# Attention scores in three fp32r passes on split keys and queries, instead of one fp32 matmul

**Profiler page.** The page is one execution under the profiler, slowest core; times in us unless marked ns, Lnnn a source line. Parts: engine busy times, 40 slices in busy tenths (PEclk is TensorE's granted clock), DMA queues, the critical chain, the costliest instruction groups (busy, mean ns, idle before and its releaser), DMA issues.

```text
span 1494.9 us, 27083 instructions
## 1 busy us (share of the span) xinstructions
PE 1474.0 (99%) x8062; PEld 1237.1 (83%) x8062; DVE 908.6 (61%) x2211; ACT 701.8 (47%) x1556; POOL 539.7 (36%) x567
## 2 busy tenths in 40 slices
PE   9999999999999999999989999999999999999998
PEld 6788888787888888888878888888888888888886
DVE  6898989948666666666566666666663321113753
ACT  5677777746544444444445444444443211113420
POOL 0677776644444444443333444444440000000000
PEclk9999999999999999999999999999999999999999
DMA  7344344598766666667877888887653543330001
GB/s 266 95 116 135 110 141 129 152 324 249 210 198 198 196 195 194 196 197 197 234 224 212 219 217 217 214 213 211 193 166 99 168 129 92 88 107 1 0 0 57
DMA packets 269706, 245.19 MB, mean 164 GB/s; under 512 B 38082, under 2 KB 237010, under 8 KB 266130
## 3 DMA queue, kind: packets, MB, share of 16 engines
q1 hardware_dynamic: 236946, 145.81, 34.5%
q0 software_dynamic: 30912, 88.45, 20.7%
q10 hardware_dynamic: 1728, 9.44, 1.7%
HBM read 210.59 MB, written 27.26 MB: 159 GB/s over the span
## 4 chain that ended last, share of the span: by engine, by line
PE 91%; DVE 4%; issue 2%; ACT 1%; DMA 1%; POOL 0%; ACTq 0%; DVEq 0%; POOLq 0%
PE o_ps L755 15%; PE sc L726 8%; PE pt_ps L735 7%; PE sc L725 7%; PE mm L693 4%; PE mm L697 4%; PE mm L694 4%; PE out_ps L774 4%; PE out_ps L773 4%; PE out_ps L772 4%; PE o_ps L761 4%; PE bank L843 3%; PE bank L847 3%; PE bank L839 3%; PE bank L853 3%; PE tn L709 2%
## 5 line engine op out<-in xcount | busy, mean ns | idle before, releaser
L1041 ACT ACTIVATE probs<-probs,rows 128x544 f32<-128x544 f32 x256 | 191.9, 750 | 248.9 <-DVE rows L1281 243.8
L755 PEld LDWEIGHTS o_ps<-pT,vc 128*128 128x128 f32 x2048 | 267.4, 192 | 39.1 <-ACT pT L1048 18.4
L755 PE MATMUL o_ps<-pT,vc 128*128 128x128 f32 x2048 | 273.5, 277 | 9.9 <-ACT pT L1048 9.4
L1673 POOL DMA_INDIRECT vc<-in_vcache,vrow x256 | 252.8, 987 | 78.2 <-issue 78.2
L1281 DVE CUSTOM_DVE_ANT_0 probs<-sc,mask 128x544 f32<-128x544 f32 x256 | 185.2, 723 | 140.0 <-PE sc L726 138.0
L1048 ACT COPY pT<-pt_ps 128x512 f32<-128x512 f32 x256 | 149.5, 584 | 148.4 <-PE pt_ps L735 147.9
L1671 POOL DMA_DIRECT2D vown<-v_d x64 | 48.0, 750 | 392.3 <-PE o_ps L761 392.3
L726 PE MATMUL sc<-kc,q 128*128 128x288 f32 x512 | 166.4, 407 | 0.0
L693 PE MATMUL mm<-w_hi,xt_lo 128*128 128x512 f32 x384 | 158.6, 413 | 1.5 <-ACT w_hi L999 1.3
L1651 POOL TENSOR_TENSOR rstd<-var,halfs 128x4 f32<-128x4 f32 x80 | 116.9, 1462 | 107.2 <-DVE var L1241 107.2
L735 PE MATMUL pt_ps<-ident,probs 128*128 128x128 f32 x1024 | 155.0, 274 | 0.0
(11 more groups left out here) (176 smaller groups left out, 2479.7 us busy)
## 6 DMA issues: line engine op xcount, KB each, us to landing
kc<-in_kcache SPq DMA_DIRECT2D x1024, 64.0 KB
q_d<-stage SPq DMA_DIRECT2D x64, 256.0 KB, 2.4
q<-q_d POOLq DMA_DIRECT2D x64, 256.0 KB, 4.5
w_raw<-in_wqkv SPq DMA_DIRECT2D x11, 1024.0 KB, 5.8
wo_raw<-in_wo ACTq DMA_DIRECT2D x8, 1024.0 KB, 7.6
w_f<-in_w_gu SPq DMA_DIRECT2D x11, 512.0 KB, 3.9
b_gu<-in_b_gu SPq DMA_DIRECT2D x32, 172.0 KB, 5.2
a_gu_raw<-b_gu SPq DMA_DIRECT2D x10, 512.0 KB, 5.2
```

What stands on the lines that cost most here:

```text
L755: last = nc.tensor.matmul(o_ps[:, u % 2, g * P:(g + 1) * P], vc[u % 2][:, c, D * g:D * g + D], pT[:, n % 2, c * P:(c + 1) * P], start=(g = ...
L1041: nc.scalar.activation(probs[:, n % 2, 0:KEYS], probs[:, n % 2, 0:KEYS], ACT.Exp, bias=minv[:, n % 2:n % 2 + 1], scale=-1.0, accum_out=psu ...
L1673: nc.gpsimd.indirect_dma_start(out=vc[u % 2][:, i, :], out_offset=None, in_=t["vcache"], in_offset=bass.IndirectOffsetOnAxis(ap=vrow[:, u, ...
```

**Timings so far.**

- time, median of 3 runs: 1495.32 us (1494.94 to 1495.77)
- the profiled execution's own time: 1496.76 us
- its span: 1494.9 us
- TensorE busy: 1474.0 us (99%)
- VectorE busy: 908.6 us (61%)
- ScalarE busy: 701.8 us (47%)
- GpSimd busy: 539.7 us (36%)
- mean granted TensorE clock: 0.997 of full speed

**Reference program.**

```python
q = _rope(_rmsnorm(einsum('bsd,ed->bse', x, Wq)), pos)
k = _rope(_rmsnorm(einsum('bsd,ed->bse', x, Wk)), pos)
...
k_all = concatenate([k_cache[block_table], k], axis=1)    # 512 + 32 keys
v_all = concatenate([v_cache[block_table], v], axis=1)
scores = einsum('bqhd,bkhd->bhqk', q, k_all) * SCALE
scores = where(valid, scores, -1e+30)
probs = softmax(scores, axis=-1)
o = einsum('bhqk,bkhd->bqhd', probs, v_all)
x = x + einsum('bse,de->bsd', o, Wo)
```

**Change tried.** The fp32 score matmuls become three fp32r passes. ScalarE rounds the keys of a pair to fp32r (k_hi, three buffers) and the queries of a unit (q_hi); VectorE subtracts to get k_lo and q_lo; TensorE sums q_lo k_hi, q_hi k_hi and q_hi k_lo in PSUM. The keys are split three pairs ahead and the queries a unit ahead. The scaling of the 32 own probabilities of a pair moves from VectorE to ScalarE. The wo loads of the second half are issued two pairs later and all wo splits run two pairs later (`h + 8` becomes `h + 10`). The angle computations of the start are begun one pass sooner. The last group of the b_gu adapters is loaded after all scores, since its room holds k_hi and q_hi until then.

```diff
@@ -93,6 +93,8 @@
 TURN_BANKS = 3
 STAGES = 4
 K_BUFS = 3
+KH_BUFS = 3
+PRE_GROUPS = GROUPS - 1
 TURN_LAG = 3
 READ_LAG = 4
 X_AHEAD = 3
...
@@ -124,17 +126,17 @@
 
 
 WO_GROUP = 4
+OUT_LAG = PAIRS + 3
 
 
 def wo_load_slot(half, j):
-    return TILES * PAIRS * half + (WO_GROUP * j + 5 if half else 0)
+    return TILES * PAIRS * half + (WO_GROUP * j + WO_GROUP + OUT_LAG - PAIRS if half else 0)
 
 
 def wo_split_slot(half, h):
-    return TILES * PAIRS * half + h + 8
-
-
-OUT_LAG = PAIRS + 3
+    return TILES * PAIRS * half + h + WO_GROUP + OUT_LAG - PAIRS + 3
+
+
 
 
 def build(nc, t):
...
@@ -162,7 +164,10 @@
         ATT_OUT = 2 * HQH * HID + 4 * HQH * P
 
         att = ExitStack()
-        sb(att, "pad0", [P, REST_FIRST])
+        sb(att, "pad0", [P, 2 * PRE_GROUPS * F])
+        k_hi = sb(att, "k_hi", [P, KH_BUFS, NPP + 1, PSIZE], F32R)
+        q_hi = sb(att, "q_hi", [P, 2, HKH, P], F32R)
+        sb(att, "pad6", [P, 2 * F - KH_BUFS * KEYS - 2 * HKH * P])
         vc0 = sb(att, "vc0", [P, CHUNKS, HKH * D])
         wo_hi = sb(att, "wo_hi", [P, HQH, HID], F32R)
         wo_lo = sb(att, "wo_lo", [P, HQH, HID], F32R)
...
@@ -191,6 +196,16 @@
         vc = (vc0, vc1)
         kc = (kc0, kc1, kc2)
         att.close()
+
+        split = ExitStack()
+        sb(split, "pad7", [P, REST_FIRST + 2 * CHUNKS * HKH * D + ATT_OUT])
+        kl0 = sb(split, "kl0", [P, NPP + 1, HKH * PSIZE], F32R)
+        q_lo = sb(split, "q_lo", [P, 2, HKH, P], F32R)
+        sb(split, "pad8", [P, 24])
+        kl1 = sb(split, "kl1", [P, NPP + 1, HKH * PSIZE], F32R)
+        kl2 = sb(split, "kl2", [P, NPP + 1, HKH * PSIZE], F32R)
+        kl = (kl0, kl1, kl2)
+        split.close()
 
         first = ExitStack()
         xt_hi = sb(first, "xt_hi", [P, TILES, KT, P], F32R)
...
@@ -567,14 +586,17 @@
             lead = -B % K_BUFS
             for b in range(lead):
                 gather(b, 1, (B + b) % K_BUFS)
-            with sp.Fori(0, GROUPS) as g:
+            def load_b_gu(g, m, row):
+                sp.dma_start(b_gu[RANK * m:RANK * m + RANK, g].rearrange("p o w f -> p (o w f)"),
+                             t["b_gu"][bass.ds(row, 1)].rearrange("o p c -> (o p) c")).then_inc(bgu_in, 16)
+
+            with sp.Fori(0, PRE_GROUPS) as g:
                 found = adapters(g * SEQ_PER_GROUP, SEQ_PER_GROUP, 15)
                 for j in range(2 * K_BUFS):
                     gather(2 * K_BUFS * g + lead + j, 1, j % K_BUFS)
                     for m in range(SEQ_PER_GROUP * j // (2 * K_BUFS), SEQ_PER_GROUP * (j + 1) // (2 * K_BUFS)):
-                        sp.dma_start(b_gu[RANK * m:RANK * m + RANK, bass.ds(g, 1)].rearrange("p o w f -> p (o w f)"),
-                                     t["b_gu"][bass.ds(found[m], 1)].rearrange("o p c -> (o p) c")).then_inc(bgu_in, 16)
-            for b in range(lead + 2 * K_BUFS * GROUPS, B):
+                        load_b_gu(bass.ds(g, 1), m, found[m])
+            for b in range(lead + 2 * K_BUFS * PRE_GROUPS, B):
                 gather(b, 1, (B + b) % K_BUFS)
 
             def load_f(f, j):
...
@@ -593,6 +615,9 @@
                 for j, r in enumerate(adapters(g * SEQ_PER_GROUP, SEQ_PER_GROUP, 15)):
                     sp.dma_start(a_gu_raw[:, bass.ds(g * SEQ_PER_GROUP + j, 1)].rearrange("p o w c -> p (o w c)"),
                                  t["a_gu"][bass.ds(r, 1)].rearrange("o p c -> (o p) c")).then_inc(agu_in, 16)
+            sp.wait_ge(scored, ALL_PAIRS)
+            for m, row in enumerate(adapters(PRE_GROUPS * SEQ_PER_GROUP, SEQ_PER_GROUP, 15)):
+                load_b_gu(slice(PRE_GROUPS, GROUPS), m, row)
             sp.wait_ge(pv_done, HKH * (UNITS - 1))
             load_f(0, 0)
             sp.wait_ge(bgu_in, 16 * B)
...
@@ -718,13 +743,16 @@
                 else:
                     pe.wait_ge(masked, n)
                 if g == 0:
-                    pe.wait_ge(k_in[u % K_BUFS], 16 * (NPP + 1) * (u // K_BUFS + 1))
-                    pe.wait_ge(q_in[u % 2], 16 * (u // 2 + 1))
-                keys = kc[u % K_BUFS]
-                cols = slice(PSIZE * g, PSIZE * g + PSIZE)
-                nc.tensor.matmul(sc[:, SC0:512], q[:, u % 2, g, :], keys[:, 0:NPP // 2, cols], start=True, stop=True)
-                nc.tensor.matmul(sc[:, 512:SC0 + KEYS], q[:, u % 2, g, :], keys[:, NPP // 2:NPP + 1, cols],
-                                 start=True, stop=True).then_inc(scored, 1)
+                    pe.wait_ge(q_lo_made, u + 1)
+                pe.wait_ge(k_lo_made, n + 1)
+                khi = k_hi[:, n % KH_BUFS]
+                klo = kl[u % K_BUFS][:, :, PSIZE * g:PSIZE * g + PSIZE]
+                qhi, qlo = q_hi[:, u % 2, g, :], q_lo[:, u % 2, g, :]
+                for o, pages in ((sc[:, SC0:512], slice(0, NPP // 2)), (sc[:, 512:SC0 + KEYS], slice(NPP // 2, NPP + 1))):
+                    nc.tensor.matmul(o, qlo, khi[:, pages], start=True, stop=False)
+                    nc.tensor.matmul(o, qhi, khi[:, pages], start=False, stop=False)
+                    last = nc.tensor.matmul(o, qhi, klo[:, pages], start=False, stop=True)
+                last.then_inc(scored, 1)
 
             def turn_probs(n):
                 u, g = divmod(n, HKH)
...
@@ -1041,6 +1069,27 @@
                 nc.scalar.activation(probs[:, n % 2, 0:KEYS], probs[:, n % 2, 0:KEYS], ACT.Exp, bias=minv[:, n % 2:n % 2 + 1],
                                      scale=-1.0, accum_out=psum_[:, n % 2:n % 2 + 1]).then_inc(exped, 1)
 
+            def split_q(u):
+                act.wait_ge(q_in[u % 2], 16 * (u // 2 + 1))
+                nc.scalar.copy(q_hi[:, u % 2], q[:, u % 2]).then_inc(q_hi_made, 1)
+
+            def split_k(n):
+                u, g = divmod(n, HKH)
+                if g == 0:
+                    act.wait_ge(k_in[u % K_BUFS], 16 * (NPP + 1) * (u // K_BUFS + 1))
+                if n >= KH_BUFS:
+                    act.wait_ge(scored, n - KH_BUFS + 1)
+                nc.scalar.copy(k_hi[:, n % KH_BUFS], kc[u % K_BUFS][:, :, PSIZE * g:PSIZE * g + PSIZE]
+                               ).then_inc(k_hi_made, 1)
+
+            def norm_own(n):
+                act.wait_ge(inverted, n + 1)
+                u, g = divmod(n, HKH)
+                if g == 0 and u >= 1:
+                    act.wait_ge(own_turned, u)
+                nc.scalar.activation(own_probs[:, S * g:S * g + S], probs[:, n % 2, L:KEYS], ACT.Copy,
+                                     scale=rinv[:, n % 2:n % 2 + 1]).then_inc(own_normed, 1)
+
             def read_pt(n):
                 act.wait_ge(probs_turned, n + 1)
                 if n >= 2:
...
@@ -1091,19 +1140,34 @@
                     square(i)
                 if i >= 1 and not is_v(i - 1):
                     scale_heads(i - 1)
-                if i == 5:
+                if i == 4:
                     act.wait_ge(setup_v, 15)
                     nc.scalar.activation(sin_t, red, ACT.Sin).then_inc(setup_a, 1)
-                if i == 6:
+                if i == 5:
                     act.wait_ge(setup_v, 22)
                     nc.scalar.activation(cos_t, trig, ACT.Sin).then_inc(setup_a, 1)
                     nc.scalar.activation(minv[:, 0:1], trig[:, 0:1], ACT.Exp)
                 if blk + 1 < len(BLOCK_ORDER) and 3 <= tile < 3 + KT:
                     split_w(blk + 1, tile - 3)
-                if i in (PASSES - 4, PASSES - 3):
-                    exps(i - PASSES + 4)
+                if i == PASSES - 5:
+                    split_q(0)
+                    split_k(0)
+                if i == PASSES - 4:
+                    split_k(1)
+                    split_q(1)
+                    exps(0)
+                if i == PASSES - 3:
+                    split_k(2)
+                    exps(1)
+                    norm_own(0)
             for n in range(ALL_PAIRS):
                 read_pt(n)
+                if n + 1 < ALL_PAIRS:
+                    norm_own(n + 1)
+                if n + 3 < ALL_PAIRS:
+                    split_k(n + 3)
+                if n % HKH == 0 and HKH <= n < ALL_PAIRS - HKH:
+                    split_q(n // HKH + 1)
                 if n % HKH == 0 and n > 0:
                     read_o(n // HKH - 1)
                 for half in range(HALVES):
...
@@ -1278,21 +1342,32 @@
                     dve.wait_ge(mask_made, n // HKH + 1)
                 if n >= 2:
                     dve.wait_ge(probs_turned, n - 1)
+                    dve.wait_ge(own_normed, n - 1)
                 nc.vector.tensor_tensor_reduce(out=probs[:, n % 2, 0:KEYS], in0=sc[:, SC0:SC0 + KEYS], in1=mask[:],
                                                scale=-SCALE, scalar=BIG, op0=ALU.add, op1=ALU.min,
                                                accum_out=minv[:, n % 2:n % 2 + 1]).then_inc(masked, 1)
 
             def norm_probs(n):
                 dve.wait_ge(exped, n + 1)
+                if n >= 2:
+                    dve.wait_ge(own_normed, n - 1)
```

(28 more changed lines are left out.)

**Estimate beforehand.** TensorE was taken to pace the attention. From 1495 us, 35 came off for scores, 11 for wo loads and 2 for angles; 16 were added for wo splits and ill-fitting orders, giving 1463 us, range 1440 to 1485.

**After the run.** Run time stayed within half a per cent, down by 0.29%.

| | before | after |
|---|---|---|
| median | 1494.77 us (1492.19 to 1495.77, 8 runs) | 1490.16 us (1486.42 to 1493.59, 8 runs) |
| ratio, 95% interval | 1 | 0.9971 (0.9959 to 0.9984) |
| span of the profiled execution | 1494.9 us | 1487.0 us |
| busy: TensorE, VectorE, ScalarE | 1474, 909, 702 us | 1444, 1038, 914 us |

The gain is real but small: under 5 us where 32 were forecast, and outside the range of 1440 to 1485.

The account below looks back on a forecast made before the run.

Parts of the forecast that it names:

- The saving on TensorE: Attention scores: six short fp32r passes save 0.11 to 0.17 us a pair; 0.15 over 237 pairs gives 35 us.
- both fit: Steady unit: VectorE at 10.7 and ScalarE at about 10 us stay within the new unit of 12.1 us.
- orders that don't fit: Whole kernel: an allowance of another 5 us lost to instruction orders that don't fit.
- The strongest rival of the prediction: Attention: VectorE, waiting on ScalarE inside each pair, paces at 13.3 us a unit, about 1515 us; slower had chance 0.11.
- The wo loads: Around 730 to 800 us: issuing them two pairs later ends ScalarE's wait and gains 11 us.
- The wo splits: Units with wo splits, 32 pairs: four more subtracts put VectorE over by about 1.4 us a unit, 11 us back.
- The earlier angles: Angle computations begun sooner: a gain of 1 or 2 us.
- a cost per instruction: Short fp32r passes on TensorE: a possible fixed cost each, making six take up to about 0.80 us, not 0.74.

**Why the prediction was wrong.**

The main cause: the time that TensorE saved on the scores came back as a wait for VectorE once in every unit of four pairs. The mask of the next unit was made ahead of the key split that TensorE needs to begin that unit, at the end of 5 us of VectorE work without a gap, and TensorE stood still for 0.59 us. With the two instructions exchanged and nothing else changed, the kernel took 1460.5 us, 0.978 of the time before, where the change as built took 1490.2 us, 0.997 of it.

- **The saving on TensorE was right.** It was put at 0.11 to 0.17 us a pair, 0.15 in the sum. Six short passes take 0.75 us against 0.91 for fp32, and with nearly all of the wait removed a unit took 12.16 us against 12.74, 0.145 us a pair.
- **The failed step is "both fit".** The prediction added up what VectorE and ScalarE do in a unit, 10.7 and 10 us, saw less than TensorE's 12.1, and took only 5 us off in all for orders that don't fit. The sums were even a little high: 80% and 75% busy in units of 12.67 us are 10.1 and 9.5 us. But the place of the idle time counts. VectorE idles 1.3 us before the third pair's scores come; from there its queue runs without a gap up to the key split of the next unit. From the start of the last score pass of that third pair to the first scores of the next unit it takes 5.44 us: 0.33 until VectorE begins, 4.97 of its work, 0.14 until TensorE begins. TensorE's own work in that stretch is 4.85 us, 0.59 less. So the 53 steady units gained 0.07 us each and not 0.58: 3.8 us in place of some 30.
- **Not VectorE's total.** Another 0.48 us mask in each unit, placed in the idle time, made the kernel only 0.4% slower, some 6 us, where a full VectorE would have cost 25 (57 units at 0.45); and in the exchanged order VectorE is busier, 84%, while TensorE loses only 0.07 us a unit to it. The strongest rival of the prediction, VectorE as the pacer at 13.3 us a unit, named the right engine, but as the pacer of every pair. The Trainium skill, Perfetto Trace Analysis, section "Identifying the Most-Contended Engine", says to identify the bottleneck engine by occupancy, and calls VectorE's occupancy percentage a fair measure of how close that engine is to its roofline. The traces here agree only in part: occupancy names TensorE, at 97%, but does not show what it waits for, since VectorE at 80% cost it 0.59 us a unit, and at 84%, in the other order, 0.07.
- **Not ScalarE alone either.** Leaving out its query cast changed no steady unit (12.67 us); leaving out VectorE's query subtract gave 0.12 us a unit, leaving out both gave 0.27 us, and the kernel took 0.984 of the time before. VectorE's queue and ScalarE's, which ends with the exponential, meet at the same reciprocal within 0.15 us of each other, so shortening one bares the other.
- **The wo loads were right, and a bit undersized.** Forecast: 11 us. With the later loads and splits alone the kernel took 1480.5 us, 0.9914 of the time before or 13 us less, with the excess of the four slow units at the start of the second half, 65.6 less four times 12.74 or 14.7 us, all gone. In the kernel before, ScalarE waited 4.3 to 4.4 us ahead of each of the four loads, TensorE waited 8.7 us for it, and its mean granted clock was 0.95 in that 100 us; with the later loads TensorE has no wait there and the clock is 1.00. So the score change as built cost the kernel some 9 us beside this part alone, and in the exchanged order it gains 20 (0.978 by 0.9914 is 0.9865).
- **The wo splits were oversized, though the total came out near.** Forecast: 11 us back, from units of 13.5 us in place of 12.1. The first six units grew by 6.6 us, and the four at the start of the second half, 13.53 us each, stand 3.5 us above the steady ones, 10.1 in all. But 13.53 is beside steady units of 12.67, and with mask and key split exchanged it was mostly 13.0 beside 12.16: the splits themselves cost some 0.85 us a unit, an estimated 7 us over eight units. Of the 10.1, 1.2 lie in the first unit, which has none of these splits, and for which the prediction counted nothing.
- **The earlier angles gave nothing.** One or two us were forecast. A wait of 2.5 us for the rotated queries is gone from the first passes, but a wait of 2.1 us for a weight split on VectorE stands there now, and the attention began no sooner (first unit closed at 328.6 us for 327.9). No run has this part alone, so that the one replaced the other is read from the waits and not shown.
- **The sum was nearly right for the other order, partly by luck.** With mask and key split exchanged, 0.978 of the time before is 1462 us, beside the 1463 forecast; but the larger gain of the wo loads and the smaller cost of the wo splits made up for the angles, which gave nothing, and for the start (the first unit closed at 330.0 us there).

**What to carry to other kernels.**

When the pacing engine gets faster, don't compare sums per period: follow each helper's queue from the last point where it idled to the result that the fast engine needs, hand-offs included, and compare that stretch with the fast engine's work in it. In an in-order queue, put what the next stage waits for ahead of what is needed later, such as a mask that is read a pair later. And where two chains meet, cutting one alone proves nothing about the other; cut each and both.

**What the runs showed of the hardware that was not expected.**

- Short fp32r passes cost by columns: 0.11 to 0.12 us for 256 columns and 0.13 for 288, beside 0.23 for 512, with a weight load in the trace for each. The prediction had left room for a cost per instruction, up to 0.80 us for the six of a pair; they took 0.75, and their columns alone give 0.73 by the 0.23.
- A masking started 0.43 us after the start of the last score pass that it needed, and not 0.33, when one more instruction and wait stood ahead of it, though VectorE had by then been idle for 1 us. At the head of a serial loop this counted in each unit, some 6 us in all. Its cause is open.
- VectorE ran 84% busy over 200 us of the steady stretch and held up TensorE by only 0.07 us in each unit of 12.16 us.
